# A recommender tower on eight cores: the second half of GpSimd's gathers waits for landings instead of clearing elements

## The chip, the cores and the metric

One Trainium2 chip, eight cores. Each core runs the same program on 256 of the 2048 samples; no data passes between cores. The metric is the device time of the slowest core in microseconds (us), median of three runs.

## What is computed

Per sample, 32 embedding rows of 16 numbers are looked up; all 496 pairs of rows give a dot product; with 16 dense features that makes 512 numbers, which go through three layers. All in float32.

```python
e = jnp.stack([tbl_0[ids[:, 0]], ..., tbl_31[ids[:, 31]]], axis=1)   # 2048 x 32 x 16
z = jnp.sum(e[:, row, :] * e[:, col, :], axis=2)                    # 2048 x 496
h = jnp.concatenate([z, dense_ctx], axis=1)                         # 2048 x 512
h = jnp.maximum(h @ W_top1 + b_top1, 0.0)                           # 512
h = jnp.maximum(h @ W_top2 + b_top2, 0.0)                           # 256
y = h @ W_top3                                                      # 1
```

## The kernel before

A core's 256 samples are T = 2 tiles of 128 samples, one sample per partition. The fields are put in a new order: 19 small tables (at most 1280 rows) come first and are looked up by TensorE (a one-hot matrix times the table, then VectorE chooses); the L = 13 large tables (fields 19 to 31 in the new order) are fetched from HBM by indirect DMAs that GpSimd issues, one for each tile and field: 26 gathers, numbered here 0 to 25, tile 0 first. Gather 13 + f fetches field 19 + f of tile 1, so gather 22 is field 28 and gather 25 field 31 of tile 1.

Behind each gather but the last four (`LAST_CLOSE`), GpSimd clears 448 elements per partition of a buffer that nobody reads (`spacer`, line 281).

VectorE multiplies field m with all fields before it (line 325, `prod`), first for fields below 17, then tile 0's fields 17 to 31, then tile 1's. Each such multiplication of a large field waits for its gather's semaphore. The 496 pairs fall into four blocks of 128; block k of tile t is complete when a certain field has been multiplied: block 1 with field 23, block 2 with field 28, block 3 with field 31.

TensorE works in a fixed order. `turn` (line 472) transposes a block's products and adds the 16 terms in PSUM; ScalarE copies the result (line 591, `feat`), and `layer_1` (line 481) multiplies it with the first weights. Layer 2 is line 487 and layer 3 line 494. At the end the order is: layers 2 and 3 of tile 0 with `layer_1(1, 1)` between them, `turn(1, 2)`, `layer_1(1, 2)`, `turn(1, 3)`, `layer_1(1, 3)`, and layers 2 and 3 of tile 1. The last block of tile 1 is summed by VectorE (lines 343 and 333), so that `turn(1, 3)` is one transpose.

Ahead of a turn, `stay_warm` (line 433) may issue matmuls of constants, whose results are overwritten; `WARM_TURN` names the turns and the counts.

Of the kernel before, what the change touches and what calls it, by code (L numbers as in the profile page):

```python
# [17 lines left out]


SPACER = 448  # L20
LAST_CLOSE = 4


# [15 lines left out]
WARM_LOOKED = 18  # L39


WARM_TURN = {(1, 2): 3, (1, 3): 5}


def chosen_fields(sizes, dim):
# [18 lines left out]
def build(nc, ids_rows, ids_cols, tables, small_tbl, rounds, w1, w2, dense_t, consts, out):  # L64
# [8 lines left out]
    T = B // P  # L73
    L = len(tables)
# [41 lines left out]
    with ctx:  # L116
        def sb(name, shape, dt=fp32):
            return ctx.enter_context(nc.sbuf_tensor(name, shape, dt))

        def sem(name):  # L120
            return ctx.enter_context(nc.semaphore(name))
# [5 lines left out]
        table_load = sb("table_load", [P, 1])  # L127
        spacer = sb("spacer", [P, T * L * SPACER])
        cols_i = sb("cols_i", [P, T * F], i32)
# [34 lines left out]
        gathered = [[sem(f"gathered{t}_{f}") for f in range(L)] for t in range(T)]  # L164
# [76 lines left out]
        @block.sync  # L241
        def _(sp):
            sp.dma_start(cols_i[:, :], ids_cols).then_inc(cols_in, 16)
            sp.dma_start(consts_sb[:, P:], consts[:, P:]).then_inc(consts_in, 16)
            for r in range(len(rounds)):
                f = FIRST[r]
                cols = slice(OFF[f], OFF[f] + rounds[r][0] * rounds[r][1] * D)
                sp.dma_start(tbl_sb[:, cols], small_tbl[:, cols]).then_inc(tbl_in[r], 16)
            sp.dma_start(ident, consts[:, 0:P]).then_inc(ident_in, 16)
            sp.dma_start(w1_sb[:, :, :], w1.rearrange("(k p) n -> p k n", p=P)).then_inc(w1_in, 16)  # L250
            sp.dma_start(w2_sb[:, :, :], w2.rearrange("(k p) n -> p k n", p=P)).then_inc(w2_in, 16)

            sp.dma_start(feat[P - DENSE:P, LAST, :], dense_t).then_inc(dense_in, 16)
            for t in range(T):
                sp.wait_ge(y_ready, t + 1)
                sp.dma_start(out[:, t * P:(t + 1) * P], y[:, t * P:(t + 1) * P]).then_inc(stored, 16)
            sp.wait_ge(stored, T * 16)

        @block.gpsimd
        def _(pool):  # L260

            nc.gpsimd.iota(field_gap[:, :], pattern=[[1, S]], base=0, channel_multiplier=-1).then_inc(gap_ready, 1)


            nc.gpsimd.memset(rows_low[:, :], 0.0).then_inc(low_cleared, 1)

            def gather(t, f):
                c = T * S + t * L + f
                nc.gpsimd.indirect_dma_start(  # L269
                    out=emb[:, t, LARGE_PLACE[f] * D:(LARGE_PLACE[f] + 1) * D], out_offset=None, in_=tables[f],  # L270
                    in_offset=bass.IndirectOffsetOnAxis(ap=cols_i[:, c:c + 1], axis=0),
                ).then_inc(gathered[t][f], 16)

            pool.wait_ge(cols_in, 16)
            order = [(t, f) for f in range(EARLY) for t in range(T)]
            order += [(t, f) for t in range(T) for f in range(EARLY, L)]
            for i, (t, f) in enumerate(order):
                gather(t, f)

                if i < T * L - LAST_CLOSE:  # L280
                    nc.gpsimd.memset(spacer[:, i * SPACER:(i + 1) * SPACER], 0.0)  # L281

        @block.vector
        def _(dve):
# [60 lines left out]
            def multiply(m, t0, t1):  # L345

                if m >= F - 2 and (t0, LAST) in SUMS:
                    add_earlier_terms(t0, m - 1)
                if m in LARGE_PLACE:
                    for t in range(t0, t1):  # L350
                        dve.wait_ge(gathered[t][LARGE_PLACE.index(m)], 16)
                else:

                    r = next(r for r, (n, _) in enumerate(rounds) if PLACE[r] <= m < PLACE[r] + n)
                    dve.wait_ge(emb_ready, T * (r + 1))
                before = pairs_done(t0, m) - 1
                if before and before % BREAK_EVERY == 0:


                    dve.wait_ge(paired, before)  # L360
                pairs(m, t0, t1).then_inc(paired, 1)
                for t, k in SUMS:
                    if t0 <= t < t1 and last_field(k) == m:
                        add_terms(t, k)
# [41 lines left out]
        def _(pe):  # L406
# [23 lines left out]
            def stay_warm(count, into):  # L430

                for _ in range(count):
                    nc.tensor.matmul(into[:, :], ones[:, 0:P], ones, start=True, stop=True)  # L433
# [16 lines left out]
            def turn(i):  # L450
# [10 lines left out]

                stay_warm(WARM_TURN.get((t, k), 0), into)
                if (t, k) in SUMS:
# [238 lines left out]
```

## Time and profile before

| | us |
|---|---|
| median of 3 runs (lowest, highest) | 57.62 (57.41, 57.85) |
| the profiled execution: its time | 57.81 |
| the same: span of its slowest core, first to last instruction | 55.2 |
| spans of the eight cores | 54.1 to 55.2 |
| busy in that span: TensorE / VectorE / ScalarE / GpSimd | 48.6 / 36.6 / 16.3 / 38.1 |

The span of each core runs from its first to its last instruction; the time of the execution is 2.6 us longer than the longest span. A busy share is a mean over a span with several stages, and TensorE's busy time holds the constant matmuls too.

### The profile page before, as it was taken

The page shows a single profiled execution, that of the slowest core. Times are in us where ns is not written, and L with a number is a line of the kernel's source. Part 1 is how long each engine was busy: PE and PEld are TensorE (multiplying, and loading weights), DVE is VectorE, ACT ScalarE, POOL GpSimd, SP SyncE. Part 2 cuts the span into 40 slices and gives each one's busy share as a digit, 9 for nine tenths or more (in the row PEclk, how much of TensorE's full clock was granted, in tenths as well). Part 3 has the DMA queues.
Part 4 walks back from the last instruction along what each step waited for, and adds up shares of the span by engine and source line. Part 5 has one row for each costly group of instructions (what it writes and reads, how often), then busy time and mean ns, then how long its engine had stood idle before and what let it go on. Part 6 is the DMA issues. An engine that isn't in the chain of part 4 may idle for free.

```text
span 55.2 us, 963 instructions; the slowest of 8 cores (54.1 to 55.2 us)
## 1 busy us (share of the span) xinstructions
PE 48.6 (88%) x350; PEld 39.4 (71%) x350; DVE 36.6 (66%) x86; ACT 16.3 (30%) x43; POOL 38.1 (69%) x54
## 2 busy tenths in 40 slices
PE   4999999989999995999799999999996297959960
PEld 2327799969996442989699999999971296529910
DVE  1049878899959999899999999431244469935100
ACT  0903970699970220011001010281041001015040
POOL 4019888888988888988889888998887773000000
PEclk9999999999999999999999999999999999999999
DMA  0288989998720000000000011000100000000000
GB/s 0 41 95 239 238 291 279 320 312 244 229 6 6 6 6 4 8 6 6 6 1 5 6 18 6 0 6 6 6 6 6 6 6 6 0 0 0 12 0 0
DMA packets 3100, 3.36 MB, mean 61 GB/s; under 512 B 851, under 2 KB 2200, under 8 KB 3096
## 3 DMA queue, kind: packets, MB, share of 16 engines
q1 hardware_dynamic: 2244, 3.07, 20.6%
q0 software_dynamic: 832, 0.21, 4.8%
q8 instruction: 3, 0.05, 0.4%
q10 hardware_dynamic: 20, 0.02, 0.1%
q14 instruction: 1, 0.01, 0.1%
HBM read 3.30 MB, written 0.00 MB: 60 GB/s over the span
## 4 chain that ended last, share of the span: by engine, by line
POOL 64%; DMA 10%; issue 9%; PE 7%; POOLq 3%; DVE 2%; ACT 2%
POOL emb L269 44%; POOL spacer L281 19%; DMA cols_i<-in_ids_cols 5%; DMA emb<-in_tbl,cols_i 4%; PE wide L487 3%; POOLq L116 3%; PE wide L481 2%; DVE prod L325 1%; DVE summed L333 1%; PE turned L494 1%; ACT h L633 1%; PE turned L472 1%; ACT feat L591 0%; ACT y L636 0%
## 5 line engine op out<-in xcount | busy, mean ns | idle before, releaser
L269 POOL DMA_INDIRECT emb<-in_tbl,cols_i x26 | 26.8, 1031 | 7.2 <-issue 4.5
L325 DVE TENSOR_TENSOR prod<-emb 128x192 f32<-128x192 f32 (+25 forms) x52 | 22.7, 473 | 7.9 <-DMA emb<-in_tbl,cols_i 6.5
L472 PE MATMUL turned<-consts_sb,prod 128*128 128x128 f32 (+1 forms) x80 | 10.1, 280 | 2.3 <-DVE prod L325 2.3
L472 PEld LDWEIGHTS turned<-consts_sb,prod 128*128 128x128 f32 (+1 forms) x80 | 9.3, 191 | 3.6 <-DVE prod L325 2.3
L281 POOL MEMSET spacer<- 128x448 f32 x22 | 10.8, 490 | 0.0
L425 PE MATMUL wide<-tbl_sb,onehot 128*128 128x128 f32 (+1 forms) x76 | 10.4, 286 | 0.3 <-ACT emb L584 0.3
L425 PEld LDWEIGHTS wide<-tbl_sb,onehot 128*128 128x128 f32 x76 | 9.7, 191 | 0.5 <-issue 0.4
L481 PE MATMUL wide<-feat,w_sb 128*128 128x128 f32 x64 | 8.5, 278 | 0.7 <-ACT feat L591 0.4
L481 PEld LDWEIGHTS wide<-feat,w_sb 128*128 128x128 f32 x64 | 7.7, 192 | 1.1 <-ACT feat L591 0.5
L316 DVE COPY_PREDICATED wide<-bits,wide 128x128 f32<-128x128 int32 (+7 forms) x17 | 7.2, 451 | 1.3 <-issue 1.1
L591 ACT COPY feat<-turned 128x128 f32<-128x128 f32 (+1 forms) x6 | 1.6, 265 | 18.1 <-PE turned L472 13.9
L433 PE MATMUL turned<-const-bfloat16-1.0 128*128 128x512 bf16 x26 | 6.2, 381 | 0.0
L433 PE MATMUL wide<-const-bfloat16-1.0 128*128 128x512 bf16 x12 | 4.6, 545 | 0.8 <-PEq L694 0.8
L433 PEld LDWEIGHTS turned<-const-bfloat16-1.0 128*128 128x128 bf16 x26 | 2.5, 99 | 2.7 <-issue 0.2
L472 PE MATMUL wide<-consts_sb,prod 128*128 128x128 f32 x32 | 4.0, 279 | 0.3 <-DVE prod L325 0.3
L574 ACT ACTIVATE onehot<-distance,consts_sb 128x512 f32<-128x512 f32 (+1 forms) x6 | 4.1, 686 | 0.2
L472 PEld LDWEIGHTS wide<-consts_sb,prod 128*128 128x128 f32 x32 | 3.8, 195 | 0.5 <-issue 0.5
L487 PE MATMUL wide<-h,w_sb 128*128 128x128 f32 x32 | 4.0, 277 | 0.0
L571 ACT ACTIVATE distance<-turned,consts_sb 128x512 f32<-128x512 f32 (+1 forms) x5 | 3.2, 649 | 2.4 <-PE turned L410 2.2
L487 PEld LDWEIGHTS wide<-h,w_sb 128*128 128x128 f32 x32 | 3.7, 192 | 0.0
L433 PEld LDWEIGHTS wide<-const-bfloat16-1.0 128*128 128x128 bf16 x12 | 1.4, 126 | 2.7 <-issue 2.4
L584 ACT COPY emb<-wide 128x64 f32<-128x64 f32 (+3 forms) x10 | 1.6, 210 | 4.9 <-DVE wide L316 2.7
(36 smaller groups left out, 22.7 us busy)
## 6 DMA issues: line engine op xcount, KB each, us to landing
w_sb<-in_w SPq DMA_DIRECT2D x1, 1024.0 KB
tbl_sb<-in_small_tbl SPq DMA_DIRECT2D x2, 256.0 KB
w_sb<-in_w SPq DMA_DIRECT2D x1, 512.0 KB
tbl_sb<-in_small_tbl SPq DMA_DIRECT2D x1, 480.0 KB
emb<-in_tbl,cols_i POOLq DMA_INDIRECT x26, 2.4
tbl_sb<-in_small_tbl SPq DMA_DIRECT2D x1, 192.0 KB
tbl_sb<-in_small_tbl SPq DMA_DIRECT2D x1, 160.0 KB
consts_sb<-in_consts SPq DMA_DIRECT2D x1, 64.0 KB
```

Of the source, the lines that this page charges most:

```text
L116: with ctx:
L269: nc.gpsimd.indirect_dma_start(out=emb[:, t, LARGE_PLACE[f] * D:(LARGE_PLACE[f] + 1) * D], out_offset=None, in_=tables[f], in_offset=bass. ...
L281: nc.gpsimd.memset(spacer[:, i * SPACER:(i + 1) * SPACER], 0.0)
L316: nc.vector.copy_predicated(cand[:, :, :, 0:b - a], mask.unsqueeze(3).to_broadcast([P, nb, ns, b - a]), cand[:, :, :, a:b]).then_inc(halve ...
L325: return nc.vector.tensor_tensor(prod[:, t0:t1, r:r + m, :], a, b, ALU.mult)
L425: last = nc.tensor.matmul(cand[:, t * (banks_of[r] // T) + b, s, :], onehot[:, f, t * P:(t + 1) * P], tbl_sb[:, OFF[f]:OFF[f] + WIDTH[f]], ...
L433: nc.tensor.matmul(into[:, :], ones[:, 0:P], ones, start=True, stop=True)
L472: last = nc.tensor.matmul(into[0:rows, 0:P], src[:, d, :] if terms > 1 else summed[:, :], ident, is_transpose=True, start=(d == 0), stop=( ...
L481: last = nc.tensor.matmul(bank(n)[:, cols], w1_sb[:, k, n * P:(n + 1) * P], feat[:, k, cols], start=(k == 0 and t == 0), stop=(k == LAST), ...
L487: return nc.tensor.matmul(into, w2_sb[:, k, m * P:(m + 1) * P], h1[:, k, t * P:(t + 1) * P], start=(k == 0), stop=(k == N1 - 1))
L571: nc.scalar.activation(distance[:, 0:n], spread_bank(j)[:, 0:n], ACT.Abs, bias=minus_row_no).then_inc(distance_ready, 1)
L574: nc.scalar.activation(onehot[:, fs[0]:fs[-1] + 1, :].rearrange("p f b -> p (f b)"), distance[:, 0:n], ACT.Relu, bias=one, scale=-1.0).the ...
```

## The change

Gathers 0 to 12 stay as they are, each followed by its clear. Gather 13 follows the clear of gather 12 with no wait. Gathers 14 to 22 are each preceded by a wait for the landing of the gather two before, and no clear follows gathers 13 to 21 any more. Gathers 23 to 25 wait for nothing, as before. Of the constant matmuls, the three ahead of `turn(1, 2)` go, and of the five ahead of `turn(1, 3)` two stay.

```diff
+SPACED = 13
 LAST_CLOSE = 4
-WARM_TURN = {(1, 2): 3, (1, 3): 5}
+WARM_TURN = {(1, 3): 2}
             for i, (t, f) in enumerate(order):
+                if SPACED < i <= T * L - LAST_CLOSE:
+                    u, g = order[i - 2]
+                    pool.wait_ge(gathered[u][g], 16)
                 gather(t, f)
-                if i < T * L - LAST_CLOSE:
+                if i < SPACED:
                     nc.gpsimd.memset(spacer[:, i * SPACER:(i + 1) * SPACER], 0.0)
```

## Rows read from the trace of the kernel before

**Rows 1.** Span and mean granted TensorE clock of cores.
```profile
core 0: 55.2 us, clock 1.000
...
core 6: 54.7 us, clock 0.998
```

**Rows 2.** Chain that ended last, core 0: start us, us, what.
```profile
3.66 0.27 issue
...
40.15 0.49 POOL spacer L281
40.63 0.16 issue
40.80 0.95 POOL emb L269
41.75 0.30 issue
...
44.94 2.44 DMA emb<-in_tbl,cols_i
...
47.40 0.69 DVE prod L325
...
48.11 0.68 DVE summed L333
...
48.84 0.33 PE turned L472
```

**Rows 3.** Timeline of core 0: gathers 13 and 24, and field 28's multiplication.
```profile
25.24 1.05 POOL L269 DMA_INDIRECT emb<-in_tbl,cols_i  x1 [0.17 <-issue]
...
43.19 0.63 DVE L325 TENSOR_TENSOR prod<-emb 128x448 f32<-128x448 f32 x1 [0.94 <-DMA emb<-in_tbl,cols_i]
43.37 1.26 POOL L269 DMA_INDIRECT emb<-in_tbl,cols_i  x1 [0.30 <-issue]
```

**Rows 4.** Gathers' issue to landing, core 4, those issued from 28 to 31 us.
```profile
DMA to landing us min/median/max: 2.3/2.5/2.6
```

**Rows 5.** The same of core 7, gathers issued from 31 to 34 us.
```profile
DMA to landing us min/median/max: 2.6/2.8/3.0
```

**Rows 6.** The same of core 4, gathers issued from 12 to 15 us.
```profile
DMA to landing us min/median/max: 4.0/4.7/5.5
```

**Rows 7.** VectorE's waits on core 0: us in total, times, longest.
```profile
DVE prod L325 <- DMA emb<-in_tbl,cols_i: 6.5, 7, 1.1
```

**Rows 8.** VectorE's timeline of core 0: the last long run without a wait.
```profile
27.54 6.97 DVE L325 TENSOR_TENSOR prod<-emb 128x400 f32<-128x400 f32 x13
```

**Rows 9.** TensorE's timeline, core 0: constant matmuls and turns (1, 2) and (1, 3).
```profile
41.42 0.83 PE L433 MATMUL turned<-const-bfloat16-1.0 128*128 128x512 bf16 x3
43.87 2.07 PE L472 MATMUL turned<-consts_sb,prod 128*128 128x128 f32 x16 [1.62 <-DVE prod L325]
...
47.29 1.25 PE L433 MATMUL turned<-const-bfloat16-1.0 128*128 128x512 bf16 x5
48.84 0.32 PE L472 MATMUL turned<-consts_sb,summed 128*112 128x128 f32 x1 [0.29 <-DVE summed L333]
```

**Rows 10.** The same of core 6.
```profile
42.61 0.82 PE L433 MATMUL turned<-const-bfloat16-1.0 128*128 128x512 bf16 x3
43.45 2.07 PE L472 MATMUL turned<-consts_sb,prod 128*128 128x128 f32 x16
...
46.87 1.25 PE L433 MATMUL turned<-const-bfloat16-1.0 128*128 128x512 bf16 x5
48.38 0.32 PE L472 MATMUL turned<-consts_sb,summed 128*112 128x128 f32 x1 [0.26 <-DVE summed L333]
```

**Rows 11.** Core 6, 36 to 42 us: length, busy us of PE, PEld, DVE, ACT, POOL; granted clock.
```profile
36.00:42.00 6.00, 6.00 (x55) 5.96 (x54) 2.49 (x5) 2.22 (x8) 5.20 (x8) 1.00 0.05 4
```

**Rows 12.** Two constant matmuls in a row, TensorE's timeline of core 2.
```profile
42.34 0.60 PE L433 MATMUL turned<-const-bfloat16-1.0 128*128 128x512 bf16 x2 [0.16 <-issue]
```

**Rows 13.** Chain of core 3: a turn of tile 1 that took longer.
```profile
43.17 2.83 PE turned L472 x16
```

## The prediction

> **What bounds the kernel now.** I read the spans first: core 0 ends last at 55.2 us, core 6 at 54.7 [rows 1]; the time is that of the slowest core, so more than one core has to be followed. Then the chain of waits of core 0, which lies on GpSimd nearly all the way: gather, clear, a gap of 0.16, the next gather [rows 2]. Undisturbed that is 0.95 + 0.49 + 0.16 = 1.60 us a gather; from gather 13 at 25.24 [rows 3] to gather 22 at 40.80 [rows 2] it was (40.80 - 25.24) / 9 = 1.73. The reader is to see that the clear is no work for anybody: it is a spacer. VectorE has 6.97 us of multiplications without a gap from 27.54, so up to 34.51 it is VectorE that is late and not the gathers [rows 8]; only then come its 7 waits for gathers, 6.5 us in all [rows 7]. The gathers issued from 32 us on are thus the ones that set the end on core 0. From the last landing at 44.94 + 2.44 = 47.38, field 31's multiplication, its sum and the turn at 48.84 follow one on the other [rows 2].
>
> TensorE's timeline shows the second limit. On core 0 it stands idle 1.62 us ahead of turn (1, 2), waiting for field 28's product, and 0.29 ahead of turn (1, 3) [rows 9]. On core 6 the constant matmuls end and turn (1, 2) begins at once, and only 0.26 is idle before turn (1, 3) [rows 10]; that core's TensorE was busy for all of 36 to 42 us [rows 11]. So core 0 waits for gathers, while core 6 is held almost as hard by its own TensorE, which runs 42.61 - 41.42 = 1.19 us behind core 0's at the same point.
>
> **The change part by part.**
>
> *The clears.* Gathers 13 to 21 lose theirs: 9 x 0.49 us on GpSimd. Nothing reads that buffer. Without a clear the gap to the next gather is 0.30 instead of 0.16 [rows 2], so gather 14 starts 0.30 behind the end of gather 13, at 25.24 + 1.05 + 0.30 = 26.59.
>
> *The nine waits.* The trace before has no gather that waits for a landing, so I bound it. If the landing is always there in time, the pace is GpSimd's own, 0.95 + 0.30 = 1.25 us. If the landing is what ends last, two gathers take one landing time plus the restart behind a wait. A landing takes 2.5 us from the issue [rows 4], 2.8 to 3.0 in the worst stretch of this part of the run [rows 5]. The restart is 0.27 where GpSimd waited for the indices at the start [rows 2]; behind a clear it is 0.16, which is the lower end. That gives (2.5 + 0.27) / 2 = 1.39, from 1.25 up to (3.0 + 0.27) / 2 = 1.64. I take 1.39, since the median landing and GpSimd's own restart are the nearest rows. Queued behind a waiting gather are only later gathers; VectorE is the one that waits for those. Gather 22 then starts at 26.59 + 8 x 1.39 = 37.7 instead of 40.80, 3.1 us earlier (bounds 36.6 and 39.7). Gathers 23 to 25 keep their spacing, so the last landing on core 0 moves from 47.38 to 44.3, and with the unchanged 1.46 us of VectorE's tail (47.38 to 48.84) the turn could start at 45.74.
>
> VectorE keeps up: from 34.51 its multiplications take some 0.6 us each [rows 3] and a gather comes every 1.39.
>
> *The constant matmuls.* On core 0 they cost nothing now: the waits of 1.62 and 0.29 behind them are cover [rows 9]. With gathers 3.1 us earlier that cover is gone, and on core 6 there never was one. Field 28's product, at 43.82 on core 0 [rows 3], comes at 40.7, ahead of the place where TensorE reaches turn (1, 2): 41.42 on core 0, 42.61 on core 6 (where the constant matmuls began). From there TensorE sets the pace. On core 6, from the start of turn (1, 2) to the start of the constant matmuls behind `layer_1` it took 46.87 - 43.45 = 3.42 us; two constant matmuls take 0.60 [rows 12]. Turn (1, 3) can thus begin at 42.61 + 3.42 + 0.60 = 46.63 on core 6 instead of 48.38, and at 41.42 + 3.42 + 0.60 = 45.44 on core 0. Taken apart: had all eight constant matmuls stayed, core 6 would stand at 42.61 + 0.84 + 3.42 + 1.25 = 48.12, a gain of 0.26. On such a core it is the removal that pays, on core 0 it is the gathers; neither part alone moves the slowest core far.
>
> *The sum.* Core 0: the later of 45.74 (gathers) and 45.44 (TensorE), so 3.1 off its span, 52.1. Core 6: the later of 46.63 (TensorE) and about 45.7 (core 0's gathers), so 48.38 - 46.63 = 1.75 off its span, 52.95. The slowest core changes, and the longest span falls from 55.2 to 52.95: 2.25 us. On the profiled execution that is 57.81 to 55.56; the median of the runs is 0.19 lower, so I put 2.25 off 57.62: 55.4 us.
>
> What the bounds do to it: at a pace of 1.64 gather 22 starts at 39.7, core 0 gains 1.1 and ends at 54.1, a time of 56.5. At 1.25 core 6 still ends at 52.95. If no core's TensorE were as late as core 6's, a mid position (0.6 us earlier) would give 54.7. One thing can hit the new limit: on core 3 turn (1, 2) took 2.83 us [rows 13] where others took 2.07; such a delay now goes straight to the end, and on a late core it would make 0.76 more, 56.1.
>
> **The rivals.**
>
> *The gathers and VectorE's multiplications get in each other's way.* Gather 24 started at 43.37, inside the multiplication of 43.19 to 43.82, and took 1.26 instead of 0.95: 0.31 more, with 0.45 of the multiplication left [rows 3]. With the waits this becomes the rule: a landing releases a multiplication at once and a gather 0.27 later, so each gather begins inside one. If every gather is drawn out like that, GpSimd's own pace is 1.26 + 0.30 = 1.56; gather 22 starts at 26.59 + 8 x 1.56 = 39.1, core 0 gains 1.7 and ends at 53.5, past core 6: a time of 55.9. For it: those two rows. Against it: the start falls only 0.38 before the multiplication's end, less than gather 24 saw, so my own estimate of the stretch is 0.24. The Trainium skill, "Advanced Engine Details and Errata", section "GPSIMD Details", says that GpSimd shares a read and a write interface with VectorE and conflicts with instructions that have two SBUF inputs; the multiplication is one, and by that rule this rival is what would happen.
>
> *The wait costs what the clear cost.* If a landing plus restart takes 3.2 to 3.4 us, the pace is 1.6 to 1.7, little is won, and the time is about 57.3. Against it: that is above the 3.0 that is the longest of rows 5.
>
> *The landing gets slow, and the wait turns it into a loss.* The clears never wait for a landing; the changed loop does. The point is where two paces meet: 2 x 1.73 - 0.27 = 3.19 us from issue to landing. In the stretch with the weight and table loads, landings took 4.7 [rows 6]; at that value the pace would be 2.49, gather 22 would start at 46.5, 5.7 later than now, and the time would be 63; at 4.0, the least of rows 6, it is 2.14, 2.9 later, 60.5. Against it: the loads are over by gather 13 and rows 4 show 2.5. For it: gathers now follow each other closer on one queue.
>
> *TensorE is early.* If all cores stand near core 0's position, the time is 54.3 to 54.7.
>
> **How the numbers follow.** Forecast 0.64, 55.4, with its own range 54.8 to 56.1 (the late core's position, the delay of core 3). Gathers and multiplications in each other's way 0.18, 55.9 up to 56.5. TensorE early 0.06. The wait costs what the clear cost 0.07. Slow landings 0.05. About 1% is what a measurement of this kernel can tell from no change: faster means below 57.04. The first three are faster, 0.88; the fourth is the same, 0.07; the fifth slower, 0.05. The range 54.7 to 56.5 leaves out the last two and part of the early case.
>
> **What would show it.** In the profile after, gathers 14 to 22 stand 1.3 to 1.5 us apart with no clear between them, gather 22 starts near 37.7 on core 0, and the restart behind a wait is near 0.27. VectorE's waits for gathers shrink; its last sum ends 3 us earlier. TensorE has no idle time ahead of turn (1, 2) on any core. On the slowest core, which need not be core 0, the chain goes through TensorE's matmuls of layer 2, `layer_1(1, 1)` and turn (1, 2) and not through GpSimd. The granted clock stays at 1.00. I am wrong if the gathers' spacing stays above 1.6, if a chain on GpSimd still ends last on a core above 53.5 us, or if landings past 26 us take over 3 us.

## The result and the profile after

The changed kernel is slower: 61.41 us median (58.77 to 65.89, 5 runs) against 57.77 (57.41 to 57.85, 5 runs). The ratio over the least disturbed runs is 1.0244 [1.0175, 1.0314]; what disturbs the others is here the effect itself, so the medians of all runs are given with it. The profiled execution took 65.43 us.

The spans of its cores (us from the first to the last instruction, granted TensorE clock):

```profile
core 0: 53.5 us, clock 1.000
core 1: 63.6 us, clock 0.919
...
core 3: 54.2 us, clock 1.000
core 4: 52.7 us, clock 1.000
```

One core sets the time; the other seven end between 52.7 and 54.3. In all five runs the slow ones were core 1, core 3 or both (56.9 to 64.1), and the rest stayed within 52.5 to 54.9. So the comparison to make is core 1 against core 4, which runs the same program and ends first. But core 4 isn't typical in all it does, and where the other cores differ from it, it is said.

The gathers, GpSimd's timeline of core 4 (start us, us, instruction, idle time before it and what ended it), gathers 13, 14, 19 and 22:

```profile
25.42 1.05 POOL L270 DMA_INDIRECT emb<-in_tbl,cols_i  x1 [0.17 <-issue]
26.78 1.19 POOL L270 DMA_INDIRECT emb<-in_tbl,cols_i  x1 [0.30 <-issue]
...
33.95 0.95 POOL L270 DMA_INDIRECT emb<-in_tbl,cols_i  x1 [0.45 <-DMA emb<-in_tbl,cols_i]
...
38.09 1.18 POOL L270 DMA_INDIRECT emb<-in_tbl,cols_i  x1 [0.33 <-DMA emb<-in_tbl,cols_i]
```

They answer to [rows 2, 3]: the pace is (38.09 - 25.42) / 9 = 1.41 us where core 0 had 1.73 before, and most waits cost nothing beyond the 0.30 that any next gather costs. On core 1 gathers 13 and 22 start at 24.65 and 37.59, a pace of 1.44. On these two cores the gathers did what was intended. On the other six they did less: the pace is 1.50 on cores 0 and 5 and 1.58 to 1.60 on cores 2, 3, 6 and 7. Most of the difference is one wait. Core 7, gathers 19 and 20:

```profile
34.13 0.99 POOL L270 DMA_INDIRECT emb<-in_tbl,cols_i  x1 [0.32 <-DMA emb<-in_tbl,cols_i]
36.96 1.14 POOL L270 DMA_INDIRECT emb<-in_tbl,cols_i  x1 [1.84 <-DMA emb<-in_tbl,cols_i]
```

Gather 20 waits for the landing of gather 18, which took 3.26, 3.92 and 3.96 us on cores 5, 6 and 7, and 2.60 on core 4. On the six cores gathers 19 and 20 stand 2.06 to 2.90 us apart. On core 7 the trace has one 16-KB packet of the instruction queue from 34.17 to 35.57 us; 30 of the gather's 32 packets start by 34.86, the last two at 35.56 and 35.61. On core 4 that packet is over at 34.07, ahead of all 32. That it holds the landing up is likely and wasn't tested.

That is the smaller loss. Now the chain that ended last on core 1, from 27.95 us on:

```profile
27.95 2.71 PE wide L476 x16
30.68 0.27 ACT feat L595
30.95 7.18 another core or an unknown queue
38.15 0.27 ACT feat L595
38.41 5.75 another core or an unknown queue
44.18 0.28 ACT feat L595
44.50 2.07 PE wide L485 x8
46.57 3.41 PE wide L476 x16
```

GpSimd isn't in it. ScalarE stands idle for 7.18 and 5.75 us ahead of two copies of turned features into `feat`, and the profile finds no releaser. What they wait for is known from the code: the last matmul of the turn ahead, which adds one to a semaphore. Such an increment, by which an engine tells that work is done, is called a count here. TensorE's and ScalarE's timelines of core 1 at turns (0, 2) and (0, 3):

```profile
30.91 2.04 PE L476 MATMUL turned<-consts_sb,prod 128*128 128x128 f32 x16
...
35.89 0.27 PE L476 MATMUL turned<-consts_sb,prod 128*112 128x128 f32 x1 [0.36 <-issue]
...
38.15 0.27 ACT L595 COPY feat<-turned 128x128 f32<-128x128 f32 x1 [7.20 <-remote]
44.18 0.27 ACT L595 COPY feat<-turned 112x128 f32<-112x128 f32 x1 [5.77 <-remote]
44.50 2.07 PE L485 MATMUL wide<-feat,w_sb 128*128 128x128 f32 x8 [4.88 <-ACT feat L595]
```

and the same of core 4:

```profile
30.20 2.05 PE L476 MATMUL turned<-consts_sb,prod 128*128 128x128 f32 x16
32.97 1.91 PE L476 MATMUL turned<-consts_sb,prod 128*112 128x128 f32 x16
...
32.28 0.27 ACT L595 COPY feat<-turned 128x128 f32<-128x128 f32 x1 [2.64 <-PE turned L476]
34.92 0.27 ACT L595 COPY feat<-turned 112x128 f32<-112x128 f32 x1 [2.37 <-PE turned L476]
```

The lag of a hand-over, from here on, is the copy's start less the end of the turn's last matmul. On core 4 it is 32.28 - 32.25 = 0.03 and 34.92 - 34.88 = 0.04 us. On core 1 it is 38.15 - 32.95 = 5.2 and 44.18 - 36.16 = 8.0. Every such lag on cores 4 to 7 is 0.04. On cores 0 to 3 the longest are 1.75, 8.0, 0.90 and 3.02, all between 27 and 45 us, while gathers are issued or landing, and turn (1, 3) is at 0.04 on every core. ScalarE's and VectorE's counts stay prompt: where TensorE waited for one on core 1, it started 0.05 us behind ScalarE's copy and 0.15 behind VectorE's work, as on core 4.

A further loss follows from these lags. Windows of core 1 (length; busy us of PE, PEld, DVE, ACT, POOL; granted clock):

```profile
36.00:40.00 4.00, 1.31 (x9) 0.97 (x8) 2.18 (x5) 0.27 (x1) 2.83 (x3) 1.00 0.09 6
40.00:44.00 4.00, 0.00 (x0) 0.00 (x0) 3.43 (x5) 0.00 (x0) 2.35 (x2) 0.52 0.08 6
44.00:48.00 4.00, 3.50 (x16) 3.50 (x17) 1.39 (x3) 1.73 (x5) 0.00 (x0) 0.50 0.00 0
48.00:52.00 4.00, 4.00 (x28) 4.00 (x27) 0.00 (x0) 0.27 (x1) 0.00 (x0) 0.70 0.00 0
```

TensorE has nothing to do from 39.6 to 44.5, its granted clock falls to the 1.2 GHz level (0.50), and it stays there while the work resumes: the 8 matmuls of `layer_1` take 2.07 us where core 4 needs 1.06.

### The profile page after: what moved, and what is told of

Same layout as the page of the kernel before. It is cut to its first block, busy times and chain, and to the rows that moved or that the text cites. A ratio compares the mean times of both kernels' runs of the same rounds, so it can differ in the third digit from the quotient of the medians.

```text
span 63.6 us, 943 instructions; the slowest of 8 cores (52.7 to 63.6 us)
## 1 busy us (share of the span) xinstructions
PE 51.3 (81%) x344; PEld 42.4 (67%) x344; DVE 37.1 (58%) x86; ACT 16.7 (26%) x43; POOL 33.4 (53%) x45
## 4 chain that ended last, share of the span: by engine, by line
PE 55%; another core or an unknown queue 20%; DVE 16%; ACT 3%; issue 2%; DVEq 0%
PE wide L429 13%; DVE prod L329 11%; PE wide L476 10%; PE wide L485 8%; PE wide L437 7%; PE wide L491 6%; DVE wide L320 5%; PE turned L476 3%; PE turned L414 3%; ACT feat L595 2%; PE wide L414 1%; PE wide L498 1%; PE turned L437 1%; PE turned L498 1%
## 5 line engine op out<-in xcount | busy, mean ns | idle before, releaser
L485 PE MATMUL wide<-feat,w_sb 128*128 128x128 f32 x64 | 9.8, 301 | 7.9 <-ACT feat L595 5.6
L485 PEld LDWEIGHTS wide<-feat,w_sb 128*128 128x128 f32 x64 | 8.6, 209 | 9.3 <-ACT feat L595 6.3
L403 DVE TENSOR_SCALAR h<-wide,consts_sb 128x128 f32<-128x128 f32 x2 | 0.7, 352 | 13.1 <-PE wide L485 13.0
L285 POOL MEMSET spacer<- 128x448 f32 x13 | 6.3, 487 | 0.0
L476 PE MATMUL wide<-consts_sb,prod 128*128 128x128 f32 x32 | 5.7, 351 | 0.3 <-DVE prod L329 0.3
L476 PEld LDWEIGHTS wide<-consts_sb,prod 128*128 128x128 f32 x32 | 5.3, 213 | 0.5 <-issue 0.5
L437 PE MATMUL turned<-const-bfloat16-1.0 128*128 128x512 bf16 x20 | 4.7, 381 | 0.0
L437 PEld LDWEIGHTS turned<-const-bfloat16-1.0 128*128 128x128 bf16 x20 | 2.0, 99 | 2.0
```

Of the source, the lines that this page charges most:

```text
L476: last = nc.tensor.matmul(into[0:rows, 0:P], src[:, d, :] if terms > 1 else summed[:, :], ident, is_transpose=True, start=(d == 0), stop=( ...
L485: last = nc.tensor.matmul(bank(n)[:, cols], w1_sb[:, k, n * P:(n + 1) * P], feat[:, k, cols], start=(k == 0 and t == 0), stop=(k == LAST), ...
```

## The experiments

Theories after the first look: (A) close gathers on GpSimd hold back TensorE's counts; (B) the new waits do; (C) the missing constant matmuls do. Lags are those of the eight turns' copies, read as above on every core of the one profiled execution of each kernel; for the other executions there are only times, spans and clocks.

**1. The gathers' part alone.** The changed kernel with the constant matmuls of before:

```
-WARM_TURN = {(1, 3): 2}
+WARM_TURN = {(1, 2): 3, (1, 3): 5}
```

> The gather part of the change alone; all eight constant matmuls stay. In the changed kernel the increment of TensorE's semaphore that releases ScalarE's copy of a turn came up to 5.8 us behind the turn's last matmul on cores 0 to 3 (0.04 us in the kernel before), from 30 us on, and the core that it hit worst ended at 63.6 us. Theory A, gathers that follow each other in under 1.5 us hold these increments back: still there, one core of 0 to 3 ends past 56 us, 58 to 66 us. Theory B, GpSimd's waits on landings hold them back: the same here. Theory C, the missing constant matmuls let TensorE fall idle and its clock fall: gone here, every core at clock 1.00, about 56.8 us (core 6 held by its constant matmuls).

64.87 us median (56.84 to 66.49, 5 runs), against 57.74 (57.40 to 58.38, 19 runs) of before. In three runs one or two of cores 1 to 3 took 59 to 65 us; two had none, and came to 56.84 and 57.08. In the profiled one of these the lags on cores 0 to 3 are up to 1.86, and 0.04 on cores 4 to 7. C falls: the delay is there with all constant matmuls.

**2. The matmuls' part alone.** The kernel before with `WARM_TURN = {(1, 3): 2}`.

> The kernel before with the smaller set of constant matmuls alone; gathers and clears as before. Theories A and B: no increment is late, granted clock 1.00 on all cores, 57.3 to 57.8 us, because the gathers set the end. Theory C: a core loses its clock, 58 us or more.

57.79 us (57.65 to 58.35, 10 runs), ratio 1.0032 [0.9997, 1.0067]: no change, and no lag. But the three constant matmuls had kept something up. Core 3, TensorE's timeline and windows:

```profile
43.94 3.13 PE L472 MATMUL turned<-consts_sb,prod 128*128 128x128 f32 x16 [2.48 <-DVE prod L325]
...
44.00:46.00 2.00, 2.00 (x12) 2.00 (x13) 1.59 (x2) 0.00 (x0) 1.56 (x2) 0.66 0.06 4
```

Without them TensorE is idle for 2.48 us, the clock drops, and the turn takes 3.13 us for 2.07 [rows 9]; on this core the copy had to wait for it, and its span is 55.5.

**3. No waits.** The changed kernel without its three new lines, so the gathers come even closer:

```
-                if SPACED < i <= T * L - LAST_CLOSE:
-                    u, g = order[i - 2]
-                    pool.wait_ge(gathered[u][g], 16)
```

> The changed kernel without its nine waits: from gather 13 on the gathers follow each other at GpSimd's own pace, 1.25 us, with no clear and no wait. Theory A (closeness): increments of TensorE late on cores 0 to 3 by at least as much as in the changed kernel, 58 us or more, and copies that come several us late. Theory B (the waits): no increment later than 0.1 us, every core at clock 1.00 and 52 to 54 us, 55 to 56.5 us in all.

65.71 us (64.97 to 66.82, 6 runs); cores 0 to 3 at 59.6 to 63.2, cores 4 to 7 at 51.9 to 52.7. Turn (0, 2) and its copy on core 0, then on core 4:

```profile
30.89 2.04 PE L473 MATMUL turned<-consts_sb,prod 128*128 128x128 f32 x16
...
42.54 0.27 ACT L592 COPY feat<-turned 128x128 f32<-128x128 f32 x1 [11.94 <-remote]
...
30.79 2.04 PE L473 MATMUL turned<-consts_sb,prod 128*128 128x128 f32 x16
...
32.87 0.27 ACT L592 COPY feat<-turned 128x128 f32<-128x128 f32 x1 [2.69 <-PE turned L473]
```

A lag of 42.54 - 32.93 = 9.6 us beside one of 0.04. B falls: without any wait it is worse.

**4. Waits and clears.** The changed kernel, clearing as before (`if i < T * L - LAST_CLOSE`).

> The changed kernel with its nine waits, and the clears of gathers 13 to 21 kept too, so that the spacing is again 1.6 us or more while GpSimd waits for the same landings. Theory A (closeness): no increment is late before 41 us, clock 1.00 on all cores, 57 to 58 us. Theory B (the waits): increments late by 1 us or more between 27 and 41 us on cores 0 to 3, 58 us or more.

57.81 us (57.22 to 58.57, 10 runs), ratio 0.9976 [0.9937, 1.0014]; every lag 0.04 in the profiled execution (57.22). With the clears back the spacing is 1.60 us or more and the delay is gone, though the waits are there.

**5 to 7. How close is too close.** The kernel before with shorter clears behind gathers 13 to 21, of 160, 304 and 392 elements for 448:

```
+LATE_SPACER, LATE_FROM = 304, 13
...
+                    n = SPACER if i < LATE_FROM else LATE_SPACER
+                    nc.gpsimd.memset(spacer[:, i * SPACER:i * SPACER + n], 0.0)
```

> The kernel before (all eight constant matmuls, no waits), but the clears behind gathers 13 to 21 are 160 elements long instead of 448: by the clear's 490 ns for 448 about 0.19 us, so a gather every 1.30 us. Theory A in its first form (the rate of the gathers counts): TensorE's increments are late on cores 0 to 3 as with 1.25 us and no clear, 64 us or more. Theory A in its second form (a clear between two gathers is what protects, however short): copies 0.04 us behind their turn, all cores at clock 1.00, 56 to 57 us.

> The same with clears of 304 elements, about 0.34 us, so a gather every 1.45 us, which is about the spacing that the changed kernel has from its waits. By the rate: late increments on cores 0 to 3 in some executions, as in the changed kernel, 57 to 66 us. By the clear as protection: none, 56.5 to 57.2 us. If the point lies between 1.45 and 1.6 us the rate theory gives a middle result here and a bad one at 1.30.

> The kernel before with clears of 392 elements behind gathers 13 to 21, about 0.43 us: a gather every 1.54 us. 1.45 to 1.48 us showed late increments, 1.60 none. If the point lies under 1.54, every copy is prompt and the time 57.0 to 57.5 us (9 x 0.06 = 0.5 less); if it lies between 1.54 and 1.6, copies on cores 0 to 3 are late by 0.3 us and more in some executions and the time is 57.7 to 62 us.

The undisturbed spacing is that of gathers which no multiplication draws out. 160 elements (1.36 us): 63.46 us (61.53 to 65.19, 6 runs), lags up to 6.19. 304 (1.48): 62.19 (57.73 to 62.84, 4 runs), a lag of 3.04 on core 3 and up to 0.92 on the other three. 392 (1.55): 57.61 (57.32 to 58.80, 10 runs), ratio 0.9972 [0.994, 1.0005]; all lags 0.04 but for turn (1, 2) on three cores, 0.34 to 0.63, behind the close gathers 23 to 25 that before has too. A short clear between two gathers does not protect; the spacing counts, and between these kernels the step lies from 1.48 to 1.55 us. It is not a sharp one: the mean from gather 13 to 22 on cores 4 to 7 is 1.54 to 1.66 us with 304 elements and 1.62 to 1.66 with 392, and one of the ten executions with 392 has core 1 at 56.6 us, which may be a late count; one of the kernel before, on another chip, has it at 56.9.

**8. Each gather waits for the one before it.** `order[i - 1]` for `order[i - 2]`, with the constant matmuls of before: no clear, gathers 2.7 to 2.8 us apart.

> The changed kernel with all eight constant matmuls, and each of gathers 14 to 22 waits for the gather directly before it, still with no clear: one every 2.5 + 0.3 = 2.8 us, one in flight. By the rate: no late increment before 50 us, all cores alike at clock 1.00 or a little under it (TensorE waits for gathers), 9 x 1.2 us later than before, 67 to 70 us. By the clear as protection: increments late by 1 us and more on cores 0 to 3, and these cores longer than 4 to 7.

68.12 us in its one run, on all cores alike (65.1 to 66.3), and for another reason. Core 0, gather 15, a copy, and turn (1, 2):

```profile
29.79 1.33 POOL L270 DMA_INDIRECT emb<-in_tbl,cols_i  x1 [1.57 <-DMA emb<-in_tbl,cols_i]
...
32.52 0.27 ACT L595 COPY feat<-turned 128x128 f32<-128x128 f32 x1 [2.66 <-PE turned L476]
...
52.53 3.68 PE L476 MATMUL turned<-consts_sb,prod 128*128 128x128 f32 x16 [7.60 <-DVE prod L329]
```

Lags are 0.04 on every core; TensorE waits 7.60 us for products of late gathers. So in this run the missing clears did no harm by themselves.

**9. Does the count come late, or does ScalarE wake up late?** The kernel of experiment 3, with SyncE waiting for the same counts as ScalarE and then loading one row:

```
+            for n in range(2):
+                sp.wait_ge(turned_ready, 4 + n)
+                sp.dma_start(watch[:, n * B:(n + 1) * B], dense_t[0:1, :]).then_inc(watched, 16)
```

> The close gathers without waits, and SyncE too waits for the counts of turns (0, 2) and (0, 3), then issues a small load into a scratch tile, so that its issue marks when it saw the count. If TensorE's increment itself comes late, SyncE's two loads are issued within 0.2 us of ScalarE's two copies, several us behind the turns' last matmuls. If ScalarE alone wakes late, SyncE's loads are issued within 0.2 us of the end of the turns, us ahead of the copies. 64 to 67 us in both cases.

66.46 us (65.96 to 67.00, 3 runs). Core 1: SyncE's two loads, ScalarE's copy, and the tile view of turn (0, 3)'s matmuls:

```profile
44.50 0.85 SPq L258 DMA_DIRECT2D watch<-in_dense_t  x2
...
44.51 0.27 ACT L597 COPY feat<-turned 128x128 f32<-128x128 f32 x1 [13.11 <-remote]
...
L478 PE MATMUL turned<-consts_sb,prod x16: 269/313/465, 33.5 to 44.7; 128*112 128x128 f32 x16
...
  issue: 6.8, 11
```

Both waiters go at the same moment, 11.7 us after the end of turn (0, 2) at 32.79. The count itself is late. The changed kernel's own trace says so too: it holds when the semaphore rose, and on core 1 that was at 38.12 and 44.16, 0.02 to 0.03 ahead of the two late copies. And TensorE is held: turn (0, 3), 1.91 us of matmuls on core 4, runs from 33.5 to 44.7, idle 11 times for 6.8 us "until issue", waiting for nothing that the profile shows. So the delay lies between TensorE and the semaphore, and not with the engine that waits.

**10. The same DMA traffic without GpSimd.** The kernel before, with a load of 128 rows of 64 bytes by SyncE after each of nine landings:

```
+                sp.wait_ge(gathered[(12 + n) // L][(12 + n) % L], 16)
+                sp.dma_start(extra[:, n * D:(n + 1) * D], tables[n][0:P, :]).then_inc(loaded, 16)
```

> The kernel before, gathers and clears as they are (1.6 us apart), and SyncE issues one more small load of 128 rows of 64 bytes from HBM into a scratch tile when each of gathers 12 to 20 has landed: as many small transfers and as many semaphore counts from the DMA engines as if gathers came every 0.8 us, but no more work for GpSimd. If what counts is the rate of small transfers and their counts on the DMA engines, the copies come late on cores 0 to 3 by a us and more, 60 us or more. If what counts is GpSimd's issuing (its making of descriptors close together), every copy stands 0.04 us behind its turn and the time is 57.4 to 58 us.

57.95 us in its one run; lags 0.04, but for turn (1, 2) on cores 0 and 3 (0.23 and 0.39). In this run as many more small transfers and their counts, issued by another engine, didn't do it.

**11. Half the rows.** The kernel with clears of 160, where gathers 13 to 25 fetch 64 rows for 128; half of tile 1's large fields is zero instead.

```
+                rows = P if t == 0 else P // 2
```

> The kernel with the short clears of 160 elements behind gathers 13 to 21, and every gather of tile 1 (gathers 13 to 25) fetches the rows of 64 partitions, not of 128; the other 64 partitions of tile 1's large fields hold zeros, set by VectorE at the start (some 0.3 to 1 us of VectorE before its first step). So that half of tile 1's output is not the reference's. Theory that the number of gathers (instructions) per us counts: the gathers follow at 1.4 us or closer and TensorE's counts are late by more than 2 us on some of cores 0 to 3, as with whole gathers (5.37 there), and the time is 60 us or more. Rival, that the number of rows (descriptors) per us counts: 64 rows in 1.4 us are 46 a us, in 0.9 us 71, below the 80 a us of the kernel before; every hand-over stays at 0.04 us, all spans are 52 to 54.5 us, the time is 54.5 to 57 us.

67.22 us (64.47 to 68.08, 4 runs). Core 3:

```profile
32.58 0.91 POOL L272 DMA_INDIRECT emb<-in_tbl,cols_i  x1 [0.16 <-issue]
...
33.90 0.90 POOL L272 DMA_INDIRECT emb<-in_tbl,cols_i  x1 [0.16 <-issue]
...
34.26 1.91 PE L478 MATMUL turned<-consts_sb,prod 128*112 128x128 f32 x16
...
44.70 0.27 ACT L597 COPY feat<-turned 112x128 f32<-112x128 f32 x1 [7.20 <-remote]
```

A gather of half the rows takes GpSimd nearly as long as a whole one (0.95 undisturbed) and is followed as closely; the copy comes 44.70 - 36.17 = 8.5 us late, on core 1 8.3; cores 4 to 7 stay at 0.04. Halving the rows doesn't help; what counts is nearer to the number of gathers in a time.

**12. Closeness at another place.** The kernel before without clears behind gathers 0 to 8, all others as before, and `WARM_TURN = {(1, 3): 2}`:

```
+                if CLOSE_EARLY <= i < T * L - LAST_CLOSE:
```

> No waits; the clears behind gathers 0 to 8 are left out instead, those behind gathers 9 to 21 stay at 448 elements, with the changed kernel's two constant matmuls. Gathers 0 to 9 stand 1.25 us apart, the rest 1.6, so that gather 13 starts near 22 us instead of 25.2 and the last landing comes 3.1 us earlier, as the prediction had it. If closeness only hurts where a landing is followed at once (from 15 us on, where landings take 2.4 us; before, with the loads on, they take 4 to 7), then no copy is late, clock 1.00, 52.5 to 53.5 us on all cores, 55 to 56 us in all. If the rate of issuing hurts everywhere, the one-hot steps between 5 and 17 us are late on cores 0 to 3, and these end past 56 us, 58 us or more.

81.12 us (80.73 to 88.35, 6 runs); cores 4 to 7 end at 51.8 to 52.5, cores 0 to 3 at 66 to 79. Core 1, VectorE, ScalarE, TensorE:

```profile
26.07 0.69 DVE L317 COPY_PREDICATED wide<-bits,wide 128x512 f32<-128x512 int32 x1 [13.16 <-remote]
...
27.55 0.69 ACT L572 ACTIVATE distance<-turned,consts_sb 128x512 f32<-128x512 f32 x1 [14.28 <-remote]
...
29.35 1.40 PE L426 MATMUL wide<-tbl_sb,onehot 128*128 128x160 f32 x4 [16.44 <-ACT emb L585]
```

Here TensorE's counts to VectorE are late as well, by over 13 us, and long after the last close gather (15.0 us). What has built up there does not soon go while gathers follow at 1.60.

**13 to 15. Few close gathers.** The kernel before without the clears behind `BURST = (9, 10, 11)`, `(10, 11)`, and `(3, 7, 11)`:

```
+                if i < T * L - LAST_CLOSE and i not in BURST:
```

> The kernel before without the clears behind gathers 9, 10 and 11 alone; each clear costs 0.55 us, so from the 12th gather on everything of GpSimd starts some 1.6 us earlier (estimate: three clears less what the multiplications draw out), and all other gathers keep their spacing of 1.60 us. Theory that a long run of close gathers holds TensorE's counts back: three close gathers in a row are too short for more than a few tenths of a us, as in the close gathers 22 to 25 of the kernel before; the longest span falls by about 1 us to 53.9 to 54.4 and the time is 56.6 to 57.1 us. Rival, that any close gathers while TensorE still hands over build up a delay that stays while the others follow at 1.60 us: a count of TensorE comes over 2 us late on some of cores 0 to 3 between 19 and 30 us, their spans pass 56 us, the time is 59 us or more.

> The kernel before without the clears behind gathers 10 and 11 alone: the later gathers start some 0.8 us earlier (two spacings of 1.21 us for 1.60). If the delay grows with the number of close gathers in a row, two leave at most 1 us on the counts of turns (0,0) and (0,1) of cores 0 to 3 (three left 3.79 us on core 1 in the profiled run), the longest span is 54.4 to 54.8 and the time 57.0 to 57.3 us in every run. Rival, that the delay comes at random with any close gathers: single runs above 58.5 us remain.

> The kernel before without the clears behind gathers 3, 7 and 11, so three single close pairs, each followed by gathers at 1.60 us; the late gathers start as early as with the burst of three (1.2 us earlier than before). If a delay built up by close gathers drains while the others follow at 1.60 us, single ones leave nothing: every hand-over at 0.04 us, the longest span 54.0 to 54.5, the time 56.5 to 57.0 us in every run. Rival, that nothing drains at 1.60 us and the delays add up: counts late by some us on cores 0 to 3 as with the burst, single runs at 58 us or more.

Three in a row: 56.85 us (56.45 to 59.91, 5 runs) against 57.70; in two of the five runs core 1 was over 1 us behind the others, and in the profiled one of these turn (0, 0)'s copy on core 1 is 3.79 late. The ratio 0.9803 [0.9698, 0.9908] leaves these two out. Two in a row: 57.12 (56.98 to 57.16, 4 runs) against 57.82 (57.70 to 58.15, 7 runs), ratio 0.9863 [0.9823, 0.9904]: faster than the kernel before in every run, with lags up to 1.61 that didn't reach the end. Three single ones, as many clears less as in the run of three: 62.80 (60.19 to 64.52, 4 runs). These last two kernels ran on another chip than the rest, and there cores 5 and 7 were late, cores 4 and 6 by 0.52 at most, and cores 0 to 3 prompt. ScalarE's copies on core 5 with three single ones:

```profile
35.95 0.27 ACT L592 COPY feat<-turned 128x128 f32<-128x128 f32 x1 [2.84 <-remote]
38.42 0.27 ACT L592 COPY feat<-wide 128x128 f32<-128x128 f32 x1 [2.20 <-remote]
41.56 0.27 ACT L592 COPY feat<-turned 128x128 f32<-128x128 f32 x1 [2.88 <-remote]
44.70 0.27 ACT L592 COPY feat<-turned 112x128 f32<-112x128 f32 x1 [2.88 <-remote]
```

From the copies and the ends of their turns: a lag of 2.2 to 4.1 us stays from turn (0, 0) to turn (0, 3) on this core, while its gathers follow at 1.60 to 1.75 us. Its granted clock is 1.000 over the whole span of 62.5 us, so here the delay is no matter of the clock. It begins before: waits of 0.69 us (ScalarE, at 14.34) and 2.76 us (VectorE, at 15.83) end on "remote", behind the first close pair and ahead of the second (16.30). My expectation that single ones leave nothing is refuted. Close gathers at 10 us, amid the loads and the one-hot steps, started a delay that lasted; after the bursts at 20 us the lags were gone by the third turn with three gathers, and by the sixth with two (1.61, 1.11 and 0.91 on core 5), but for turns (1, 1) and (1, 2) beside the close last gathers, with up to 1.57 and 0.63. That the place is what matters is likely and not shown: the kernels also differ in how many gathers are close, and the run of three was on another chip. That they drain there because the multiplications draw the next gathers out to 1.6 to 1.9 us is my reading and wasn't tested.

## Why the prediction was wrong

*The gathers: right on two cores of eight.* The restart behind a wait was forecast at 0.27 and is 0.26 to 0.30 where the landing was in. The pace was forecast at 1.39; it is 1.41 and 1.44 on cores 4 and 1, and 1.50 to 1.60 on the other six. Two terms were too small. The landing was taken at the median of 2.5 with 3.0 as the longest, and one that a gather waits for took 3.26 to 3.96 on cores 5 to 7. And gathers that begin inside a multiplication are drawn out to as much as 1.41, as the first rival had it. The argument against "the wait costs what the clear cost" was wrong as well: it sets 3.2 to 3.4 us for a landing and a restart against 3.0 for a landing alone, and with the restart that is 3.27. Two signs that the prediction itself named for being wrong came up on cores 6 and 7: landings over 3 us, and a chain on GpSimd that still ends last on a core above 53.5.

*The spans, where no count came late: less than half the gain.* Cores 4 to 7 ended at 52.7, 53.5, 53.9 and 54.3 us; the forecast was 52.1 to 52.95. The longest of them alone puts the gain at 55.2 - 54.3 = 0.9 us for the 2.25 forecast. On cores 2 and 4 to 7 the chain that ended last still goes through GpSimd, and TensorE did not become the limit there: on core 4 turn (1, 3) still waited 0.72 us for the last sum. So the constant matmuls' part, which I called the one that pays on late cores, paid nothing; experiments 1 and 2 show no gain of it either.

*The hand-overs: this is the step that failed and set the time.* It is "Queued behind a waiting gather are only later gathers; VectorE is the one that waits for those". From there on every term kept TensorE's positions and its hand-over to ScalarE as they were. No term and no rival let GpSimd's pace reach TensorE's counts. They came 5.2 and 8.0 us late on core 1, which is what puts its span at 63.6. Shown, for recorded executions: the gathers' part alone does it (1), the waits don't (3, 4), in that stretch the spacing decides between 1.48 and 1.55 us (5 to 7), and the count itself is late, with TensorE held (9).

*The sign was in the trace of before.* I took [rows 13], a turn of 2.83 us on core 3, for a slow turn, worth 0.76 at most. TensorE's timeline there gives 2.07 us for the 16 matmuls and the copy starts at 46.02, 0.78 after their end: it was a late count, at the one place where before has close gathers, 23 to 25. A chain view adds the time until the count arrives to the instruction that sends it.

*"The granted clock stays at 1.00": wrong* on core 1, where it fell to 0.50 after the idle time that the late counts made; and in experiment 2 on cores where the constant matmuls had bridged a wait.

Open: what carries the counts, and why GpSimd's gathers hold up TensorE's and not ScalarE's or VectorE's; why it is four cores of a chip: cores 0 to 3, but on the last chip cores 4 to 7; whether cores of a die act on each other.

One rival is untested, and the traces give a reason to take it seriously: the recorder, that is the profiler which takes the trace while the kernel runs. All times here are of recorded executions, and on just those four cores records are missing. In the changed kernel's trace cores 0 to 3 have 711 to 798 records of semaphore updates each, and cores 4 to 7, which run the same program, 1070 or 1071. It is so in all 17 traces: 607 to 906 records on cores 0 to 3 (on cores 4 to 7 in the last two kernels), 1067 to 1217 on the other four. The kernel before misses them too (760 to 874 on cores 0 to 3), so what loses records doesn't make the delay by itself. But no run here tells close gathers alone from close gathers together with the recorder, and whether the delay exists without it, or is as large, isn't known.

## What to carry to other kernels

A spacer that nobody reads may be what keeps another engine's signals prompt: before removing one, shorten it in steps, and watch how long each engine's hand-over takes, on every core. Read a pace on every core too: that of the fastest was the forecast, that of six others was not. Where a loop waits for each landing, one slow landing can cost more than a us (1.4 on core 7), so add up with the slowest landing as well as with the median. When a wait ends on "remote" or "another core", look up in the code which count it waits for, and compare the same hand-over on a core that isn't slow. Where spacing has to be given back, try a short stretch, and more than one place: two clears less in a row at 20 us gave 1.4%, nine less from 25 us on cost 6% at the median, and three single ones from 10 us on cost 9%.

## What the hardware showed unexpectedly

- In these recorded executions, indirect DMAs that GpSimd issued every 1.21 to 1.48 us held back TensorE's counts on one half of the cores, from 0.04 us to over 13; at 1.55 to 1.60 they started no delay in the stretch of gathers 13 to 21, but one that exists can last (2 to 4 us, from 16 to 45 us, in the last experiment). TensorE's matmuls stalled with it. On the same half of the cores the traces miss 16 to 43% of the semaphore records.
- The effect went with the number of gathers: halving their rows left it (8.5 us), and nine more loads by SyncE didn't bring it.
- A gather of 64 rows takes GpSimd 0.90 to 0.91 us, one of 128 rows 0.94 to 0.95, where no multiplication draws it out.
